# Look-up by selection: rounded halves written by ScalarE, more selects on VectorE, the third chunk in strips

### Which function is being tuned?

```python
e = jnp.stack([tbl_0[ids[:, 0]], tbl_1[ids[:, 1]], ..., tbl_25[ids[:, 25]]], axis=1)
combined = jnp.concatenate([dense[:, None, :], e], axis=1)          # 512 x 27 x 128
pairs = jnp.einsum('bfd,bgd->bfg', combined, combined)[:, IU0, IU1] # 351 pairs a sample
h = jnp.concatenate([dense, pairs, dense], axis=1)
h = jnp.maximum(h @ W_top1 + b_top1, 0.0)                           # 607 x 512
h = jnp.maximum(h @ W_top2 + b_top2, 0.0)                           # 512 x 256
y = h @ W_top3
```

### What was edited?

ScalarE writes the rounded half of seven tables (2, 3, 4, 5, 8, 9, 10) to PSUM in one copy each, where TensorE did it by two matmuls. VectorE makes the eighth select of tables 3, 5, 7 and 9, where ScalarE did it by two activations. ScalarE's queue sends the ids of the first table. The third chunk's gathered rows come in strips, as the last one's do, so each fill of its products needs only some of its groups; its products get memory of their own. TensorE's repeated waits in the look-up are left out, and the order of its work behind the look-ups changes.

```diff
     SIZES = [4, 4, 3, 3, 1]
-    LAST_SIZES = [4, 4, 4, 2, 1]
+    STRIP_SIZES = [4, 4, 4, 2, 1]
+    FIRST_STRIPPED = 2
     GROUPS = len(SIZES)
-    assert sum(SIZES) == sum(LAST_SIZES) == NG
+    assert sum(SIZES) == sum(STRIP_SIZES) == NG
     STARTS = [sum(SIZES[:g]) for g in range(GROUPS)]
     LAST = CHUNKS - 1
...
+    COPIED_BY_ACT = [2, 3, 4, 5, 8, 9, 10]
+    SELECTED_BY_DVE = [3, 5, 7, 9]
+
+    def dve_selects(i):
+
+        return (KS - 1) * i + sum(t < i for t in SELECTED_BY_DVE)
+
+    def act_selects(i):
+
+        return i - sum(t < i for t in SELECTED_BY_DVE)
+
+    def act_copies(i):
+
+        return sum(t <= i for t in COPIED_BY_ACT)
+
+    def pe_copies(i, k=KS - 1):
+
+        return parts_done(i, k) - act_copies(i)
 
...
-        products = sb("products", [P // PAIR, 2, TWO, PAIR * COLS])
+        products = sb("products", [P // PAIR, FIRST_STRIPPED, TWO, PAIR * COLS])
+        products_of = [products[:, c, :, :] for c in range(FIRST_STRIPPED)]
+        products_of.append(table_memory[0:P // PAIR, 0:TWO * PAIR * COLS].rearrange("p (g t) -> p g t", t=PAIR * COLS))
...
-                everywhere = ids_select[i:i + 1, :].broadcast_to([P, B])
                 if i >= RAW:
 
                     sp.wait_ge(lo_done, parts_done(i - RAW))
-                    sp.wait_ge(select_done, (KS - 1) * (i - RAW + 1))
-                    sp.wait_ge(select_act, i - RAW + 1)
-                sp.dma_start(ids_rep[:, i % RAW, :], everywhere).then_inc(ids_rep_in[i % RAW], 16)
+                    sp.wait_ge(select_done, dve_selects(i - RAW + 1))
+                    sp.wait_ge(select_act, act_selects(i - RAW + 1))
+                if i >= 1:
+                    sp.dma_start(ids_rep[:, i % RAW, :], ids_everywhere(i)).then_inc(ids_rep_in[i % RAW], 16)
...
-                if c == 2:
-                    for j in range(BLOCKS):
-                        sp.wait_ge(pairs_in[0][j], 16)
...
                         if n == 0:
-                            pool.wait_ge(ids_every_done, 1)
+                            pool.wait_ge(ids_every_done, c - FIRST_STRIPPED + 1)
                         pool.indirect_dma_start(
                             rows[:, c % 2, n, :], None, every_table,
-                            bass.IndirectOffsetOnAxis(ids_every[:, n:n + 1], 0)).then_inc(gathered[c % 2][n], 16)
+                            bass.IndirectOffsetOnAxis(ids_every[:, c - FIRST_STRIPPED, n:n + 1], 0)).then_inc(gathered[c % 2][n], 16)
...
-            def select_last(i):
+            def copy_hi(i):
+
+                act.wait_ge(hi_done, parts_done(i))
+                act.wait_ge(lo_done, parts_done(i - 1))
+                nc.scalar.copy(both[:, :, :], table_hi[i % 2][:, :, :]).then_inc(hi_copied_act, 1)
+
+            def measure_last(i):
 
                 act.wait_ge(ids_rep_in[i % RAW], 16 * (i // RAW + 1))
                 if i >= 1:
-                    act.wait_ge(select_act, i)
+                    act.wait_ge(select_act, act_selects(i))
                 nc.scalar.activation(distance[:, :], ids_rep[:, i % RAW, :], ACT.Abs,
...
+            def select_last(i):
+
+                act.wait_ge(distance_done, act_selects(i + 1))
                 nc.scalar.activation(select[i % 2][:, KS - 1, :], distance[:, :], ACT.Relu, bias=1.0,
                                      scale=-1.0).then_inc(select_act, 1)
...
+            def place_dense(c):
+                if c == 0:
+                    act.wait_ge(dense_in, 16)
+                now = slice(c * P, (c + 1) * P)
...
+            act.dma_start(ids_rep[:, 0, :], ids_everywhere(0)).then_inc(ids_rep_in[0], 16)
+            act.wait_ge(row_id_done, 2)
+            measure_last(0)
             split(0)
-            act.wait_ge(row_id_done, 2)
             select_last(0)
             split(1)
+            measure_last(1)
             select_last(1)
             for i in range(NS):
                 place_table(i)
                 if i + 2 < NS:
                     split(i + 2)
+                    if i + 2 in COPIED_BY_ACT:
+                        copy_hi(i + 2)
                 for n in range(turned_by[i - 1] if i else 0, turned_by[i]):
                     if not on_vector(n):
                         place_group(n)
-                if i + 2 < NS:
+                if i + 2 < NS and i + 2 not in SELECTED_BY_DVE:
+                    measure_last(i + 2)
                     select_last(i + 2)
-                if i == 4:
-                    place_dense()
+                if 3 <= i < 3 + CHUNKS:
+                    place_dense(i - 3)
+            keep(0)
             place_group(index_of[2, 1])
-            keep(0)
             keep(1)
+            keep(2, range(FILLS - 1))
             place_group(index_of[2, 3])
-            keep(2)
+            keep(2, [FILLS - 1])
             act.wait_ge(b1_in, 16)
             activate1(0)
             keep_last(0)
             activate1(1)
             place_group(index_of[LAST, 1])
             keep_last(1)
+            keep_last(2)
             place_group(index_of[LAST, 3])
-            keep_last(2)
             keep_last(3)
             act.wait_ge(layer1_done, M1)
             act.wait_ge(strip_out[STRIPS - 2], 16)
...
-                for k in range(KS - 1):
+                for k in range(KS if i in SELECTED_BY_DVE else KS - 1):
...
-                dve.wait_ge(hi_copied, parts_done(i, ks.start))
+                if i in COPIED_BY_ACT:
+                    dve.wait_ge(hi_copied_act, act_copies(i))
+                else:
+                    dve.wait_ge(hi_copied, pe_copies(i, ks.start))
...
             keep(0)
+            keep(1)
             place_group(index_of[2, 2])
-            keep(1)
+            keep(2, range(FILLS - 1))
             place_group(index_of[2, 4])
-            keep(2)
+            keep(2, [FILLS - 1])
             dve.wait_ge(b1_in, 16)
             rectify1(0)
             place_group(index_of[LAST, 0])
             finish(0)
             keep_last(0)
             rectify1(1)
-            place_group(index_of[LAST, 2])
             finish(1)
             keep_last(1)
+            place_group(index_of[LAST, 2])
+            keep_last(2)
             place_group(index_of[LAST, 4])
-            keep_last(2)
             keep_last(3)
             for c in range(CHUNKS - 2, CHUNKS):
...
-                    if ks[0] == COPY_BEFORE[i] and i < NS - 1:
+                    if ks[0] == COPY_BEFORE[i] and i < NS - 1 and i + 1 not in COPIED_BY_ACT:
                         copy_hi(i + 1, parts(i + 1)[0])
                     for part, done in ((table_hi, hi_done), (table_lo, lo_done)):
                         for k in ks:
-                            pe.wait_ge(done, parts_done(i, k))
-                            if k < KS - 1:
-                                pe.wait_ge(select_done, (KS - 1) * i + k + 1)
-                            else:
-                                pe.wait_ge(select_act, i + 1)
+                            if k in (ks[0], KS // 2) if i == 0 else k == 0:
+                                pe.wait_ge(done, parts_done(i, k))
+                            if part is table_hi and (k < KS - 1 or i in SELECTED_BY_DVE):
+                                pe.wait_ge(select_done, dve_selects(i) + k + 1)
+                            elif part is table_hi:
+                                pe.wait_ge(select_act, act_selects(i + 1))
                             op = nc.tensor.matmul(
                                 looked_up_place(i), part[i % 2][:, k, :], select[i % 2][:, k, :],
                                 start=(part is table_hi and k == ks[0] == 0),
...
-            def grams(c):
-
-                wait_placed(pe, GROUPS * (c + 1) - 1)
+            def grams(c, fills=range(FILLS)):
+
+                if c < FIRST_STRIPPED:
+                    wait_placed(pe, GROUPS * (c + 1) - 1)
                 if c == 0:
                     pe.wait_ge(table_placed, NS)
                     pe.wait_ge(dense_placed, 1)
-                for n in range(FILLS):
+                for n in fills:
+                    if c >= FIRST_STRIPPED:
+                        wait_placed(pe, index_of[c, n if n < FILLS - 1 else GROUPS - 1])
                     if c == 0 and n == (NS - 1) % BANKS:
                         pe.wait_ge(table_placed, NS + 1)
...
             turn(index_of[2, 0])
+            grams(0)
             turn(index_of[2, 1])
-            grams(0)
+            grams(1)
             turn(index_of[2, 2])
-            grams(1)
+            layer1(0, [0], tile_order(0)[:M1 // 2])
+            grams(2, range(FILLS - 1))
             turn(index_of[2, 3])
-            layer1(0, [0], tile_order(0)[:M1 // 2])
             turn(index_of[2, 4])
             layer1(0, [0], tile_order(0)[M1 // 2:])
-            grams(2)
+            grams(2, [FILLS - 1])
             layer1(0, range(1, BLOCKS + 1))
             turn(index_of[LAST, 0])
             layer2(0)
             gram_strip(0)
             layer1(1, range(BLOCKS + 1))
```

(74 more changed lines are left out.)

1 line of the change is left out of this document (removed).

### What does the profiler show before the change?

The page is one execution under the profiler, slowest core; times in us unless marked ns, Lnnn a source line. Parts: engine busy times, 40 slices in busy tenths (PEclk is TensorE's granted clock), DMA queues, the critical chain, the costliest instruction groups (busy, mean ns, idle before and its releaser), DMA issues.

```text
span 103.6 us, 2828 instructions
## 1 busy us (share of the span) xinstructions
PE 94.9 (92%) x1069; PEld 78.6 (76%) x1069; DVE 66.9 (65%) x148; ACT 56.8 (55%) x89; POOL 63.3 (61%) x69
## 2 busy tenths in 40 slices
PE   5948999999999999999999999993999999999950
PEld 2326878888888768888888799892998988999930
DVE  4389999799988979797890678642255057411430
ACT  4068496977979997887972765532121133311200
POOL 3877777778777777787777777777777700020000
PEclk9999999999999999999999999999999999999999
DMA  1999899676767857675687523997487520221000
GB/s 26 224 367 391 150 368 263 191 306 153 285 202 223 280 148 274 176 251 201 175 243 244 166 60 76 191 165 180 110 156 158 142 68 20 62 63 30 0 0 1
DMA packets 15314, 17.59 MB, mean 170 GB/s; under 512 B 8916, under 2 KB 10272, under 8 KB 15302
## 3 DMA queue, kind: packets, MB, share of 16 engines
q1 hardware_dynamic: 12681, 13.03, 44.7%
q0 software_dynamic: 1952, 3.95, 13.1%
q10 hardware_dynamic: 669, 0.44, 1.5%
HBM read 15.71 MB, written 1.70 MB: 168 GB/s over the span
## 4 chain that ended last, share of the span: by engine, by line
PE 81%; DMA 5%; DVE 5%; issue 3%; SPq 2%; ACT 1%; DVEq 0%
PE gram L669 34%; PE mlp L749 11%; PE gram L704 10%; PE turned L683 7%; PE gram L766 7%; DMA table<-in_table_rows 5%; PE mlp L650 5%; PE gram L718 4%; PE gram L749 3%; DVE select L524 3%; DVE table_lo L530 1%; ACT table_hi L420 1%; PE turned L749 1%; SPq L327 1%; SPq L324 1%
## 5 line engine op out<-in xcount | busy, mean ns | idle before, releaser
L395 POOL DMA_INDIRECT rows<-in_every_table,ids x45 | 47.7, 1059 | 14.5 <-issue 13.4
L669 PE MATMUL gram<-select,table_hi 128*128 128x512 f32 x88 | 34.5, 401 | 0.0
L669 PE MATMUL gram<-select,table_lo 128*128 128x512 f32 x88 | 33.7, 392 | 0.0
L524 DVE TENSOR_SCALAR select<-ids_rep,row_id 128x512 fp32r<-128x512 int32 x77 | 32.4, 488 | 1.7 <-DMA ids_rep<-in_ids_select 1.7
L669 PEld LDWEIGHTS gram<-select,table_hi 128*128 128x128 f32 x88 | 16.5, 188 | 3.5
L669 PEld LDWEIGHTS gram<-select,table_lo 128*128 128x128 f32 x88 | 16.6, 188 | 3.4
L446 ACT COPY feats<-gram 128x512 f32<-128x512 f32 (+1 forms) x12 | 13.6, 1148 | 9.6 <-PE gram L669 9.6
L401 POOL DMA_INDIRECT rows<-in_every_table,ids_every x15 | 14.2, 944 | 4.6 <-issue 4.6
L530 DVE TENSOR_TENSOR table_lo<-table,mlp 128x1024 fp32r<-128x1024 f32 (+1 forms) x12 | 13.6, 1132 | 4.6 <-PE mlp L650 4.5
L420 ACT CAST table_hi<-table 128x1024 fp32r<-128x1024 f32 (+1 forms) x12 | 12.2, 1017 | 4.2 <-DMA table<-in_table_rows 4.2
L704 PE MATMUL gram<-feats 128*54 128x54 f32 x384 | 10.4, 214 | 1.9 <-issue 1.8
(11 more groups left out here) (55 smaller groups left out, 77.1 us busy)
## 6 DMA issues: line engine op xcount, KB each, us to landing
table<-in_table_rows SPq DMA_DIRECT2D x10, 512.0 KB, 5.5
ids_rep<-in_ids_select SPq DMA_DIRECT2D x11, 256.0 KB, 4.1
pairs_scratch<-products SPq DMA_DIRECT2D x6, 216.0 KB, 3.9
w1p<-in_w_pairs SPq DMA_DIRECT2D x3, 252.0 KB
rows<-in_every_table,ids POOLq DMA_INDIRECT x45, 4.7
table<-in_table_rows SPq DMA_DIRECT2D x2, 256.0 KB, 4.3
w1d<-in_w_dense SPq DMA_DIRECT2D x2, 256.0 KB, 5.9
w<-in_w SPq DMA_DIRECT2D x2, 256.0 KB, 3.3
```

The lines of the kernel that those rows point to most:

```text
L395: pool.indirect_dma_start(rows[:, c % 2, n, :], None, every_table, bass.IndirectOffsetOnAxis(ids[:, col:col + 1], 0), element_offset=first ...
L524: nc.vector.tensor_scalar(select[i % 2][:, k, :], ids_rep[:, i % RAW, :], row_id[:, k:k + 1], None, ALU.is_equal).then_inc(select_done, 1)
L669: op = nc.tensor.matmul(looked_up_place(i), part[i % 2][:, k, :], select[i % 2][:, k, :], start=(part is table_hi and k == ks[0] == 0), st ...
```

### How fast was the old version?

| | |
|---|---|
| median of three runs | 106.41 us (105.47 to 107.56) |
| the profiled execution | 105.55 us, span 103.6 us |
| busy: PE / DVE / ACT / POOL | 94.9 / 66.9 / 56.8 / 63.3 us |
| TensorE's granted clock | full in all 40 slices |
| ACT idle ahead of the table placements, 15 to 57 us | 5.8 us |
| DVE busy, six stretches of 7 us from 8 to 50 us | 6.78, 6.38, 6.52, 6.44, 5.66, 6.40 us |
| last gather: issued by POOL / turned by PE | 81.62 / from 86.40 us |
| products of one strip, 64 matmuls | 1.07 us |
| a load of pair rows of the last chunk, issue to landing | 2.0 us (POOL's queue) |

### What did the forecast say?

The prediction took TensorE as the bound, busy 94.9 of 103.6 us. Look-ups 1.2 + start 0.3 + pause 0.9 - end 1.0 = 1.4 us saved, giving 105.0 us, range 103.0 to 106.8.

### Faster or slower?

The edit cost 0.86% of the run time.

The changed kernel takes 107.43 us (median of 20 runs, 105.72 to 109.08), the kernel before 106.38 us (20 runs beside them). The ratio is 1.0086, 95% interval 1.0055 to 1.0117: slower by nearly 1%, clear of noise. The profiled execution took 107.43 us with a span of 105.2 us, where the one of before took 105.55 with 103.6: the two traces lie 1.9 us apart, the medians 1.0. Executions of one kernel spread over some 3 us here, so the phases of a single trace are read together with the ratios. Times are medians of all executions, and ratios compare only those within 1.5% of the fastest of their kernel, so a ratio can differ from the quotient of the two times.

A forecast was written before the change was run, and what follows sets the result against it.

The forecast's parts named there:

- The end: Last chunk's new order: TensorE work covering the last strip's load shrinks from 6.4 to 4.5 us against 5.3; about 1.0 lost.
- The look-ups: Table look-ups: seven pairs of copy matmuls, 3.3 us, leave TensorE; only about 1.2 us comes back, engines being closely loaded.
- The start: Kernel start: the first table's loads leave SyncE one issue of 0.4 us earlier, giving back 0.3 us.
- The pause: Third chunk's products, behind the look-ups: of 1.8 us of issue pause on the chain, half, 0.9 us, is counted back.
- The gathers: GpSimd's gathers: the time of the last one, set by GpSimd, hardly moves; no us counted.
- the price of ScalarE's copy: Look-ups: each of seven new ScalarE copies priced like its rounding copy of the same size, 1.1 us.
- its way to slower: ScalarE falls behind, copies of tables 8 to 10 late, look-ups unchanged, pause stays, cover lost: near 107.5 us, under 2% slower.
- the lost cover: Last strip: two layer 1 passes, 1.9 us, move ahead of it, leaving 4.5 us to cover 5.3; about 1.0 us lost.

### Why was the prediction wrong?

It forecast 105.0 us, 1.4 less than before, with 103.0 to 106.8 as its range; the kernel takes 107.43 us, 1.0 more than the 106.38 measured beside it. Main cause: the new order of the last chunk. With ScalarE's first steps as before and the first ids sent by SyncE, the changed kernel took 107.16 us, and 105.32 once the old order of the last chunk was put back too (ratios 1.0081 and 0.9933 to the kernel before, intervals 1.0037 to 1.0124 and 0.99 to 0.9966). A kernel with the look-ups and the start of before, and the rest of the change (the new order, the third chunk in strips, the repeated waits left out), had a ratio like that of the whole change: 106.92 us beside 106.52, ratio 1.0097, interval 1.0051 to 1.0143.

Term by term:

- **The end, forecast as a loss of 1.0 us: wrong in size and in mechanism.** The prediction had two passes of layer 1 ahead of the last strip shorten the time that covers the last strip's way through DRAM. That cover held: in the changed kernel the last strip's load on GpSimd's queue was issued at 94.18 us and landed 2.1 later, TensorE reached its block at 98.83, and no wait for pair rows of the last chunk is listed. The prediction set the cover to the start of the last chunk's pair blocks, but this load feeds only the third of them.

  What happened is on ScalarE. It issues the three loads of the third strip's pair rows, 2.37 us of its queue, in front of the ReLU of the third chunk. Before, they began at 90.47 us, 2.3 ahead of the end of that chunk's layer 1, so the ReLU went off at 92.97. With the strips later and layer 1 split, the loads began at 92.15, the ReLU came at 94.57, and TensorE waited 1.16 us for it (1.14 to 1.2 in the five other kernels with the new order).

  In size: from layer 1 of chunk 0 to that of the last chunk, 22.42 us became 24.50; with the old look-ups and start, 24.22. With the old order and the rest of the change it was 22.79. In the pair that isolates the order, 1.3 us separate the same stretch counted from layer 2 of chunk 0 (21.01 and 19.71). So the term is 1.3 to 2.1 us, not 1.0. The wait for the ReLU is 1.2 of it; 0.35 in the changed kernel is a wait for a placement of VectorE ahead of the third strip, and the rest has no single place. In the kernel with the old look-ups and start 0.4 us came back between the look-ups and layer 1 (15.25 for 15.64 us), which the prediction did not count.
- **The look-ups, forecast as 1.2 us back: about right in the changed kernel's trace, less in the others.** That trace shows 1.4 (50.72 to 49.28 us from the first copy to the last matmul), but the seven kernels made from it that keep the copies and selects range from 49.85 to 50.78, about 0.4 back on the median (50.72 less 50.35); the 50.78 is from an execution 1.3 us above its kernel's median. Seven pairs of copies of 0.47 us left TensorE, as forecast, and ScalarE's copy took 1.02 us, but VectorE became the engine that hardly rests (6.66 to 7.00 of 7 us), and at 47 us it waits 1.1 us for ScalarE's copy; TensorE then idles 0.87 us for VectorE's subtraction.
- **The start, forecast as 0.3 us back: wrong sign.** The counted part came out: with ScalarE's steps as before, the first copy started at 5.89 and 5.90 us when ScalarE's queue sent the first ids, and at 6.43 to 6.67 when SyncE did. What outweighed it is that ScalarE measures its distances before it rounds table 0, which was in the diff and went uncounted. Its function table load, 1.28 us, had run at 0.75 us, long before there was data, though the first operation behind it waited for the table until 5.91. In the changed kernel it starts at 4.51 us, behind the wait for the first ids, and holds up the rounding: the first copy starts at 7.18 us for 6.67, and at 8.06 to 8.37 in four kernels that shared the steps. On the Trainium skill's page "ScalarE: Activation LUTs" (Step-by-step: what each stage is for) the compiler puts such a load right before the activation that needs it; the changed kernel's trace agrees. There two waits in a row stand ahead of that activation, and the load came behind both; before, one wait stood ahead of the first operation and did not hold it. Whether the number of waits decides was not tested. What the start is worth at the end is not settled: beside the new look-ups, start and ids put back left the ratio where it was (1.0081 against 1.0086); with the old look-ups and the new order, the late start had 1.0193 and the early one 1.0097, with intervals that overlap.
- **The pause, forecast as 0.9 us back: it stayed.** Issue pauses in the products are 0.37 us in the second chunk and 1.28 in the third, 1.65 together, where there was one of 1.80. In five kernels made from the changed one whose pause in the third chunk's products was at most 0.47 us, TensorE waited 0.9 to 1.3 us instead for the first chunk's pair rows from DRAM. From the end of the look-ups to layer 2 of the first chunk, 18.98 us before became 19.39, and 19.38 with start and ids put back. There the look-ups ended 1.1 us earlier than before (56.28 us for 57.39) and layer 2 began 0.7 earlier: part of what the look-ups give is lost here, which the prediction did not have.
- **The gathers, forecast to hardly move: wrong.** The last is issued at 84.96 us instead of 81.62. 1.1 us of that is the start (3.89 for 2.77), and the other 2.2 is slower issue. Beside the new order this costs next to nothing: 0.08 us of idle time stand ahead of the last turn in the chain. With the old order and ScalarE's start put back GpSimd's gathers entered the chain, TensorE idled 0.74 us for them, and the time stayed level with before (106.74 us, ratio 0.998); with the ids on SyncE too it was 105.32 (0.9933). The two intervals overlap, so a gain from the earlier gathers is not shown.

What holds of the prediction is the sign of the look-up term and the price of ScalarE's copy (1.1 us for 1.02). The time it gave for its way to slower, 107.5 us, was met by luck: that way kept the look-ups as long as before, and they were not, and its other part, the lost cover, did not happen. With the old order, ScalarE's start and the ids put back the kernel is 0.7% faster than before; how much of that the look-ups, the strips, the missing waits and the gathers each give is not settled. That the three issues delay TensorE is read from the traces: a kernel with the ReLU ahead of them was not tried, and what the last strip's loads would then cost is open.

### What carries over to other kernels?

Before moving work ahead of a late step, look at what stands in each engine's queue behind that step: DMA issues on a computing engine take its time (here 2.4 us for three), and they hurt when they slip in front of an operation that TensorE needs. When ScalarE's first steps change, look in the trace where its function table load stands: here 1.28 us moved from 0.75 to 4.51 us, in front of work that TensorE needed. When work moves from the busiest engine to two that are nearly as busy, count on a fraction of it: 3.3 us taken from TensorE gave back 0.4 to 1.4.

### What did the runs show of the hardware?

- In the changed kernel an indirect gather takes GpSimd 0.94 us with 0.30 between two, but about 1.25 when VectorE makes selects all through it. Its timeline:

```profile
33.79 0.94 POOL L420 DMA_INDIRECT rows<-in_every_table,ids  x1 [0.30 <-issue]
34.41 2.94 DVE L563 TENSOR_SCALAR select<-ids_rep,row_id 128x512 fp32r<-128x512 int32 x7
...
35.04 1.25 POOL L420 DMA_INDIRECT rows<-in_every_table,ids  x1 [0.30 <-issue]
36.59 1.18 POOL L420 DMA_INDIRECT rows<-in_every_table,ids  x1 [0.30 <-issue]
37.43 1.22 DVE L572 TENSOR_TENSOR table_lo<-table_memory,mlp 128x1024 fp32r<-128x1024 f32 x1
38.07 0.94 POOL L420 DMA_INDIRECT rows<-in_every_table,ids  x1 [0.30 <-issue]
```

  The gather that lies within the seven selects takes 1.25 us, the one mostly beside the subtraction (37.43 to 38.65) takes 0.94. The selects are not all of it: the first gather took 1.16 us in the kernel before, with VectorE idle. Four more selects can be part of why the gathers ended later; in a kernel with the old look-ups and the new order, 1.4 us of slower issue remained (2.88 to 83.17 us, for 2.77 to 81.62 before), without a known cause. In the Trainium skill, "GPSIMD Engine Reference" (Key points), GpSimd shares its SBUF interfaces with VectorE, and they contend when VectorE is in a 2-port mode or reads two SBUF inputs. The longer gathers beside the selects would fit that; that the selects run in such a mode is not shown.
- A second queue's load at the same moment went with a later small one: the first gather started at 3.7 to 4.2 us with the first table's ids sent by ScalarE at 0.76 (SyncE sends the gathers' ids at 0.75), and at 2.6 to 2.9 with them sent by SyncE behind.
- One long pause was followed by a lower clock. In the 112.31 us execution of the kernel with only ScalarE's first steps put back, TensorE paused for 2.65 us at 69.39 us, after products of small matmuls, and in the stretch behind it the granted clock was 0.53 on the mean, near the lower of its two levels (1.2 and 2.4 GHz). Columns: stretch, length, busy us of PE, PEld, DVE, ACT and POOL, granted clock, DMA share, GB/s.

```profile
64.00:71.00 7.00, 4.21 (x118) 3.67 (x114) 3.07 (x6) 1.93 (x4) 5.17 (x7) 1.00 0.75 175
71.00:78.00 7.00, 5.95 (x55) 5.53 (x55) 1.51 (x3) 1.42 (x3) 5.38 (x6) 0.53 0.35 94
78.00:85.00 7.00, 7.00 (x109) 6.48 (x109) 2.75 (x8) 1.14 (x3) 5.27 (x6) 0.98 0.53 134
```

  In the kernel before, 1.80 us of pause left the clock full. That the pause brought the clock down rests on this one trace and is not shown.
